# Layer 0 of a four-layer recurrent model: dense experts replaced by experts over gathered tokens

**Trace summary.** One profiled execution on the slowest core, in us unless ns is written; L12 is line 12 of the kernel. 1 busy time (PEld: TensorE's weight loads), 2 busy tenths in 40 slices (PEclk: granted clock), 3 DMA queues, 4 the chain that ended last, 5 costly groups with the idle time before them and its releaser, 6 DMA issues. The chain is left out here.

```text
span 4472.5 us, 65620 instructions
## 1 busy us (share of the span) xinstructions
PE 3023.8 (68%) x22266; PEld 2082.8 (47%) x22266; DVE 2326.8 (52%) x5222; ACT 1525.0 (34%) x2598; POOL 813.9 (18%) x800
## 2 busy tenths in 40 slices
PE   6999526999932314794346299999881537599990
PEld 4555414777720313442145145555571325476790
DVE  5555663111145463499553488888534468412443
ACT  4444112333322000000222188888531332243340
POOL 0000000000018301200134350000025564000015
PEclk9999757999956556897678599999995768699995
DMA  2000000000000022000034110000151000000471
GB/s 102 1 1 0 1 8 10 5 9 9 5 6 29 6 38 39 1 0 0 4 102 145 37 39 1 1 1 1 55 181 37 31 7 1 11 10 4 140 213 60
DMA packets 124861, 150.88 MB, mean 34 GB/s; under 512 B 50012, under 2 KB 95593, under 8 KB 124041
## 3 DMA queue, kind: packets, MB, share of 16 engines
q1 hardware_dynamic: 106584, 107.60, 8.7%
q0 software_dynamic: 18096, 41.06, 2.9%
HBM read 108.23 MB, written 40.37 MB: 33 GB/s over the span
## 5 line engine op out<-in xcount | busy, mean ns | idle before, releaser
L2183 DVE CUSTOM_DVE_ANT_0 decayed_sd<-decayed_sc,decayed_decay 128x512 f32<-128x512 f32 x512 | 331.7, 686 | 86.2 <-PE decayed_sc L2060 86.0
L2138 ACT ACTIVATE decayed_pr<-decayed_sd,decayed_shift 128x512 f32<-128x512 f32 x512 | 338.9, 713 | 49.5 <-DVE decayed_shift L2190 49.3
L668 PEld LDWEIGHTS experts_down<-experts_w,experts_h 128*128 128x128 f32 x2048 | 263.9, 192 | 107.1 <-issue 103.5
L2072 PEld LDWEIGHTS decayed_tr<-all_ident,decayed_pr 128*128 128x128 f32 x2048 | 223.5, 141 | 175.5 <-ACT decayed_pr L2138 101.7
L2072 PE MATMUL decayed_tr<-all_ident,decayed_pr 128*128 128x128 f32 x2048 | 276.9, 278 | 11.0 <-ACT decayed_pt L2145 10.8
L736 DVE SCALAR_TENSOR_TENSOR L0c_G<-experts_down,all_gate,L0c_G 128x128 f32 x256 | 85.5, 351 | 371.1 <-PE experts_down L668 371.1
L441 PE MATMUL experts_up<-experts_xt,experts_w 128*128 128x256 f32 x1140 | 272.0, 386 | 0.0
L702 ACT ACTIVATE experts_h<-experts_up,experts_w 128x512 f32<-128x512 f32 x256 | 175.9, 687 | 281.1 <-PE experts_up L657 279.7
L668 PE MATMUL experts_down<-experts_w,experts_h 128*128 128x128 f32 x2048 | 264.7, 275 | 0.0
L657 PE MATMUL experts_up<-all_XNT,experts_w 128*128 x512 | 258.7, 597 | 5.3 <-DMA experts_w<-in_L_experts 5.3
L198 PE MATMUL norm_turned<-all_ident,norm_xn 128*128 128x128 f32 x128 | 35.7, 434 | 299.6 <-DVE norm_xn L136 299.6
(11 more groups left out here) (468 smaller groups left out, 6377.1 us busy)
## 6 DMA issues: line engine op xcount, KB each, us to landing
experts_w<-in_L_experts SPq DMA_DIRECT2D x78, 384.0 KB, 3.4
experts_w<-in_L_experts SPq DMA_DIRECT2D x43, 579.0 KB, 4.0
experts_tok<-rows_in SPq DMA_DIRECT2D x121, 128.0 KB, 3.4
rows_out<-experts_y POOLq DMA_DIRECT2D x121, 128.0 KB, 3.4
rows_in<-linear_zero SPq DMA_DIRECT2D x43, 128.0 KB, 1.8
experts_w<-in_L_experts SPq DMA_DIRECT2D x8, 514.0 KB, 3.4
experts_b<-in_L_experts_b SPq DMA_DIRECT2D x43, 64.0 KB, 4.2
moe_w<-in_L_moe SPq DMA_DIRECT2D x4, 514.0 KB, 3.5
```

Source lines behind the costliest of these rows:

```text
L668: last = pe.matmul(down[b % 2][:, t * P:(t + 1) * P], h[:, b % 2, f, t * P:(t + 1) * P], w2, start=(f == 0 and t == 0), stop=(f == nf - 1) ...
L2072: last = pe.transpose(tr[u % TURNED][:, t * P:(t + 1) * P], pr[:, u % RING, t * P:(t + 1) * P], m.ident[:, :])
L2138: act.activation(pr[:, u % RING, :], sd[:, u % RING, :], ACT.Exp, bias=shift[:, u % RING:u % RING + 1]).then_inc(exp_ready, 1)
L2183: dve.tensor_tensor_reduce(out=sd[:, u % RING, :], in0=sc[h][:, :], in1=decay[:, qt, :], scale=1.0, scalar=-3.0e38, op0=ALU.mult, op1=ALU. ...
```

**Starting point.**

| | us |
|---|---|
| median of 3 runs | 4465.07 |
| lowest and highest run | 4442.44, 4473.7 |
| profiled execution, its own time | 4474.3 |
| its span in the trace | 4472.5 |
| mean granted TensorE clock over the span | 0.822 |

**Task.**

```python
logits = xf @ router_w + router_b
scores = jax.nn.softmax(logits, axis=-1)
G, idx = jax.lax.top_k(scores.T, K)              # 8 experts, K = 256
toks = xf[idx]
h1 = jax.nn.relu(jnp.einsum('ekh,ehf->ekf', toks, w1) + b1[:, None, :])
eo = jnp.einsum('ekf,efh->ekh', h1, w2) + b2[:, None, :]
contrib = (eo * G[..., None]).reshape(-1, h)
y = jnp.zeros_like(xf).at[idx.reshape(-1)].add(contrib)
```

**Patch.**

`layer_norm_phase` gets two hooks. `norm0` also stores each normalised block into an HBM table `xn_rows` of 4096 rows of 136 floats (128 of the token, 8 for its scores), from SP. `choice` stores the scores there, no longer writes a gate, and goes on after the marks: PE counts marks per tile, DVE turns them into the 2 x 128 token numbers of each expert in `m.CHOSEN`. In `norm0a` POOL first issues 16 gathers (8 experts x 2 halves of 128 rows) into `tok`. A new phase `experts0` (`chosen_phase`) stands before `mlp0` and runs each expert over its 256 gathered tokens; its results `y` stay in SBUF. Beside `mlp0` POOL issues 16 scatters that add `y` to rows of the HBM table `sums`, one expert after the other, and SP then loads `sums` into `m.G`. The table is zeroed by 16 more DMAs in `linear`. `bias0` and the dense `experts0` are gone, and `mix0` follows `norm0b`.

```diff
-def layer_norm_phase(nc, phase, m, src, transposed=None, tokens=None, scale=None, offset=None, extra=None, router=None, n_experts=0, loads=()):
+def layer_norm_phase(nc, phase, m, src, transposed=None, tokens=None, scale=None, offset=None, extra=None, router=None, n_experts=0, loads=(), stored=None, pool_first=None):
...
+            if stored is not None:
+                for n in range(NB):
+                    sp.wait_ge(xn_kept, n + 3)
+                    sp.dma_start(stored[n * 512:(n + 1) * 512, 0:P].rearrange("(t p) d -> p t d", p=P),
+                                 tokens[:, n * TPB:(n + 1) * TPB, :]).then_inc(rows_stored, 16)
+                sp.wait_ge(rows_stored, 16 * NB)
...
                 return
+            if pool_first is not None:
+                pool_first(pool)
             pool.sem_inc(xn_kept, 2)
...
-def expert_phase(nc, phase, m, n_experts, nf, kind, weights, acc, xt, bias=False, first=None, act_fn=None, gate=True):
+def expert_phase(nc, phase, m, n_experts, nf, kind, weights, acc, xt, bias=False, first=None, act_fn=None, gate=True, pool_beside=None, sync_beside=None):
...
+            if sync_beside is not None:
+                sync_beside(sp)
+        @block.gpsimd
+        def _(pool):
+            if pool_beside is not None:
+                pool_beside(pool)
...
+        @block.sync
+        def _(sp):
+            sp.wait_ge(score_ready, 1)
+            sp.dma_start(m.xn_rows[:, P:P + E].rearrange("(t p) e -> p t e", p=P), score[:, :, :]).then_inc(score_stored, 16)
+            sp.wait_ge(score_stored, 16)
...
+            pe.wait_ge(mark_ready, 1)
+            pe.matmul(totals[:, 0:NT * E], m.ones[:, :], flat(mark), start=True, stop=True)
+            pe.matmul(prefix[:, 0:NT * E], m.before[:, :], flat(mark), start=True, stop=True)
+            pe.matmul(count[:, 0:1], m.before[:, :], m.ones[:, 0:1], start=True, stop=True).then_inc(mark_counted, 1)
...
+            for x in range(2):
+                last = pe.transpose(turned[:, x * P:(x + 1) * P], inside[:, 4 * x:4 * x + 4, :].rearrange("p e t -> p (e t)"), m.ident[:, :])
+            last.then_inc(turned_ps, 1)
...
+            for half in range(2):
+                for x in range(2):
+                    at = (half * 2 + x) * P
+                    last = pe.transpose(turned[:, at:at + P], which[:, half, 4 * x:4 * x + 4, :].rearrange("p e t -> p (e t)"), m.ident[:, :])
+            last.then_inc(turned_ps, 1)
...
+            pe.wait_ge(turned_out, 2)
+            for half in range(2):
+                for x in range(2):
+                    for e in range(4):
+                        rows = slice(32 * e, 32 * e + 32)
+                        at = (half * 2 + x) * P
+                        last = pe.matmul(match[:, e, at:at + P], which_t[rows, half, x, :], inside_t[rows, x, :], start=True, stop=True)
+            last.then_inc(matched, 1)
...
-            link(dve.tensor_tensor(mark[:, :, :], mark[:, :, :], within[:, :, :], ALU.add))
-            link(dve.tensor_tensor(m.GATE[:, :, 0:E], mark[:, :, :], score[:, :, :], ALU.mult))
+            dve.tensor_tensor(mark[:, :, :], mark[:, :, :], within[:, :, :], ALU.add).then_inc(mark_ready, 1)
...
+            dve.wait_ge(mark_counted, 1)
+            by_expert = lambda x: x[:, 0:NT * E].rearrange("p (t e) -> p e t", e=E)
+            dve.tensor_tensor(inside[:, :, :], by_expert(prefix), mark[:, :, :].rearrange("p t e -> p e t"), ALU.add).then_inc(which_ready, 1)
...
+            link(dve.tensor_copy(counts[:, :, :], by_expert(totals)))
+            x = counts
+            for n, shift in enumerate((1, 2, 4, 8, 16)):
+                y = sums[n % 2]
+                dve.tensor_copy(y[:, :, 0:shift], x[:, :, 0:shift])
+                link(dve.tensor_tensor(y[:, :, shift:], x[:, :, shift:], x[:, :, 0:NT - shift], ALU.add))
+                x = y
+            upto, earlier = sums[0], sums[1]
...
+            link(dve.tensor_scalar(full[:, 1, :, :], upto[:, :, :], rank[:, 1:2], None, ALU.is_le))
+            dve.tensor_scalar(which[:, :, :, 0:1], full[:, :, :, 0:1], -1.0, 1.0, ALU.mult, ALU.add)
+            dve.tensor_tensor(which[:, :, :, 1:], full[:, :, :, 0:NT - 1], full[:, :, :, 1:], ALU.subtract).then_inc(which_ready, 1)
...
+            dve.wait_ge(matched, 1)
+            four = lambda x, e: x[:, :, :].rearrange("p h (x e) -> p e (h x)", e=4)[:, e, :]
+            for e in range(4):
+                last = dve.tensor_tensor(lower[:, e, :, :], match[:, e, :].rearrange("p (a b) -> p a b", b=P),
+                                         four(left, e).unsqueeze(2).to_broadcast([P, 4, P]), ALU.is_le)
+            link(last)
+            for e in range(4):
+                last = dve.tensor_reduce(four(place, e), lower[:, e, :, :], AX, ALU.add)
+            link(last)
...
+def gather_chosen(pool, m, tok, gathered):
+    for e in range(len(gathered)):
+        for half in range(2):
+            pool.indirect_dma_start(tok[:, e, half, :], None, m.xn_rows, bass.IndirectOffsetOnAxis(m.CHOSEN[:, half, e:e + 1], 0)).then_inc(gathered[e], 16)
+def add_chosen(pool, m, y, n_experts, added):
+    for e in range(n_experts):
+        if e > 0:
+            pool.wait_ge(added, 16 * 2 * e)
+        for half in range(2):
+            pool.indirect_dma_start(m.sums, bass.IndirectOffsetOnAxis(m.CHOSEN[:, half, e:e + 1], 0), y[:, e, half, :], None,
+                                    compute_op=ALU.add).then_inc(added, 16)
+def fetch_sums(sp, m, n_experts, added, collected):
+    sp.wait_ge(added, 16 * 2 * n_experts)
+    sp.dma_start(m.G[:, :, :], m.sums.rearrange("(t p) d -> p t d", p=P)).then_inc(collected, 16)
+    sp.wait_ge(collected, 16)
...
+def chosen_phase(nc, phase, m, n_experts, nf, weights, down_bias, act_fn, tok, y, gathered):
+    E = n_experts
+    width = 2 * nf * P + nf
+    RING, BANKS = 3, 4
+    HALF = 2 * P
...
+            for e in range(E):
+                if e >= RING:
+                    sp.wait_ge(down_ready, e - RING + 1)
+                sp.dma_start(w[:, e % RING, :], weights[e:e + 1, :, :].rearrange("e p n -> p (e n)")).then_inc(w_loaded[e % RING], 16)
...
+            def turn(e):
+                pe.wait_ge(gathered[e], 32)
...
+                for half in range(2):
+                    last = pe.transpose(turned[e % 2][:, half * P:(half + 1) * P], tok[:, e, half, 0:P], m.ident[:, :])
+                last.then_inc(turned_ready, 1)
...
+            def up_blocks(e):
+                pe.wait_ge(w_loaded[e % RING], 16 * (e // RING + 1))
+                pe.wait_ge(xt_ready, e + 1)
...
+                    pe.matmul(up[i % BANKS][:, 0:HALF], w[:, e % RING, f * P:(f + 1) * P], xt[:, e % 2, :], start=True, stop=True).then_inc(up_ready, 1)
...
+                    pe.wait_ge(h_ready, e * nf + f + 1)
+                    for half in range(2):
+                        last = pe.matmul(down[e % 2][:, half * P:(half + 1) * P], h[:, e % 2, f, half * P:(half + 1) * P],
+                                         w[:, e % RING, (nf + f) * P:(nf + f + 1) * P],
+                                         start=(f == 0 and half == 0), stop=(f == nf - 1), skip_group_check=True)
...
+            turn(0)
+            for e in range(E):
+                up_blocks(e)
+                if e + 1 < E:
+                    turn(e + 1)
+                if e >= 1:
+                    down_blocks(e - 1)
+            down_blocks(E - 1)
...
+        def _(dve):
+            dve.wait_ge(b2_loaded, 16)
+            for e in range(E):
+                dve.wait_ge(down_ready, e + 1)
+                dve.tensor_tensor(y[:, e, :, :], down[e % 2][:, 0:HALF].rearrange("p (h d) -> p h d", d=P),
+                                  b2[:, e, :].unsqueeze(1).to_broadcast([P, 2, P]), ALU.add).then_inc(y_step, 1)
+                dve.wait_ge(y_step, e + 1)
+                dve.wait_ge(gathered[e], 32)
+                dve.tensor_tensor(y[:, e, :, :], y[:, e, :, :], tok[:, e, :, P + e:P + e + 1].to_broadcast([P, 2, P]), ALU.mult).then_inc(y_ready, 1)
...
                 sp.dma_start(m.rows_in[j * SLOTS:(j + 1) * SLOTS, :].rearrange("(p s) d -> p (s d)", p=P), zero[:, :]).then_inc(zeroed, 16)
-            sp.wait_ge(zeroed, 16 * blocks_of_slots(12))
+            for j in range(NT * P // SLOTS):
+                sp.dma_start(m.sums[j * SLOTS:(j + 1) * SLOTS, :].rearrange("(p s) d -> p (s d)", p=P), zero[:, :]).then_inc(zeroed, 16)
+            sp.wait_ge(zeroed, 16 * (blocks_of_slots(12) + NT * P // SLOTS))
...
-            nc, "norm0", m, m.X, m.XNT, m.S, router=d["L0_router"], n_experts=8, loads=loads))
+            nc, "norm0", m, m.X, m.XNT, m.S, router=d["L0_router"], n_experts=8, loads=loads, stored=m.xn_rows))
         expert_choice_phase(nc, "choice", m, 8, BATCH * SEQ // 16)
-        with Scope(nc, "L0b") as a:
+        with Scope(nc, "L0") as a:
             rows, xt = a.sb("rows", [P, 5, P]), a.sb("xt", [P, NT * P])
+            tok, y = a.sb("tok", [P, 8, 2, P + 8]), a.sb("y", [P, 8, 2, P])
```

(15 more changed lines are left out.)

82 lines of the change are left out of this document (80 added, 2 removed).

**Forecast.** The dense experts0 was taken to be bound by TensorE at its upper clock. Terms -482.2 + 24.3 + 0.3 + 5.4 + 40 = -412 took the profiled 4474.3 to 4062, forecast as 4060 us, range 4025 to 4110.

**After the run.** New time over old: 0.9075, so faster.

The changed kernel took 4054.32 us (median of four runs, 4024.7 to 4063.32), the kernel before 4454.72 in the same comparison (4442.44 to 4473.7). The ratio is 0.9075, 95% interval 0.9016 to 0.9133. I had said 4060, with 4025 to 4110 as the range. The forecast case holds: faster, by the size named, and the work added beside `mlp0` costs nothing.

What follows compares the result with a forecast made beforehand.

Steps and rivals of the forecast that it cites:

- The forecast case: Whole kernel: the terms hold as summed, giving 4060 us; chance 0.62.
- bias0 and dense experts0 removed: Layer 0: the removed stretch from bias0's begin to mix0's is worth its whole length, 482.2 us.
- choice: New chain of PE, DVE and ACT after the marks adds 24.3 us, bounds 17 (16 products nearly free) and 34.
- norm0a: 16 gathers ahead of POOL's copies delay block 2: +5.4 us, upper bound 21.5.
- experts0, new: New phase before mlp0: eight experts at 3.75 us each plus loads, clock warm-up and hand-overs, +40 us, no weight stall.
- The rival that gathers are held: In norm0a DVE holds the gathers: +16 over the term, 4076 us; chance 0.12.
- Beside `mlp0`: Eight scatter steps of 4.7 us (3.7 to 6.2), then the load of sums: 50 of 64 us, so 0 added.
- Row 8: Trace row cited in the prediction: a layer 1 scatter took 49.28 us, ending when DVE's unbroken stream did.
- the chain did not outlast `mlp0`: Rival: the scatter chain outlasts mlp0; at 10 us a step +28, 4088 us; chance 0.12.
- the new experts had a mean granted clock of 0.87: Rival: new experts run at 1.2 GHz or wait for weights, +28, 4088 us; chance 0.12.
- the dense work is gone: Rival: dense work stays or PE still waits on it; answered no, since the diff drops the call.
- no scatter of the chain was held: Rival, slower than before: every indirect DMA held 49.28 us, +737, about 4800 us; chance 0.01.

Runs made afterwards that it cites:

- dense_left_out: Kernel before with only bias0 and the dense experts0 removed and G set to zero, none of the new work: 3991.3 us.
- match_order: Changed kernel with choice's 16 products ordered four in a row on the same 32 partitions: products 5.13 us in place of 2.09; profiled execution 4018.1 us.
- late_starts: Changed kernel plus 16 phases of 16 gathers beside a DVE stream, POOL starting 0 to 11 memsets late: six phases had one gather of 20.66 or 27.8 us.
- gathers_beside: Changed kernel plus six phases, each 16 gathers beside nothing or one kind of DVE stream: 0.96 us a gather alone, 1.28 beside tensor_scalar.
- gathers_spread: Changed kernel with ten gathers ahead of POOL's first addition in norm0a and two after each of the first three: norm0a 42.6 us, profiled execution 4054.29 us.
- chain_alone: Changed kernel with the adding scatters and the fetch of sums in a phase of their own between mlp0 and norm0b: 4090.93 us, ratio to before 0.9139.
- before_one_kind: Kernel before, with layer 1's convolution making its first tap by scalar_tensor_tensor in place of tensor_scalar: 4437.63 us, ratio 0.9910.
- after_again: Changed kernel unchanged, timed and profiled again: median 4041.8 us of six, ratio 0.9022.

**Why the prediction was right, and which terms were off.**

By its own terms, from the edges above (what a phase became longer, forecast and measured):

| term | forecast | measured |
|---|---|---|
| bias0 and dense experts0 removed | -482.2 | -482.2 (482.1 in dense_left_out) |
| up to choice's start | +0.3 | +0.4 |
| choice | +24.3 | +17.3 |
| L0rows | 0 | -2.2 |
| norm0a | +5.4 | +7.6 |
| experts0, new | +40 | +40.9 |
| mlp0, norm0b, mix0 | 0 | -0.2 |
| sum | -412 | -418.5 |

- **Choice** is the term that was mis-sized most: the 16 products over 32 partitions cost 2.1 us, not 7.5. I took the pace of products that all use the same 8 partitions (16 records, so the 8 products that I counted and not the 16 that the head of the earlier trace rows says), while the new ones go round four groups and run beside each other (match_order). It came out at my lower bound of 17, which was just this case. The rest, comparisons and scan, was near: 4.9 for four comparisons and four reductions against 5.5.
- **norm0a**: right in mechanism, 2.2 too small. Block 2 starts 23.2 us after the phase, not 21.4: POOL's first gather goes out 0.7 late and takes 1.14, and two gathers beside L143 take 1.28 and 1.45. The rival that gathers are held was worth 16 more; it did not happen here, but a hold of gathers is real (late_starts), and my reason against it, that other scatters had run beside DVE too, was no reason: in late_starts up to eleven gathers run beside DVE at 1.0 to 1.5 us before one is held.
- **Trainium skill** (SBUF — State Buffer, section "Who interferes with whom"). Its rule, that a two-port DVE instruction locks GpSimd out of their shared ports while it lasts, agrees with gathers_beside in direction: 1.28 us a gather beside tensor_scalar, 0.97 beside tensor_tensor, 0.96 alone. The Trainium skill counts copies among the instructions that can enter such a mode, and beside copies a gather takes only 1.09. I had worked out 2 or 3 us for norm0a by the rule; the two gathers beside L143 cost 0.9 together. Held until the stream's end, 20 to 49 us, is more than the rule gives, and the runs decide.
- **experts0**: 0.6 more from the load to the first product, and one wait of 0.58 for weights (at 696.39, the fifth expert), where I had taken none and bounded five. The clock was up by the second expert; its stay at the lower level (granted clock 0.51) for one more expert in gathers_spread cost about 2.
- **Beside mlp0**: a step is 5.4 us, inside my 3.7 to 6.2 and above the 4.7 that I took; chain and fetch end after 53 of 63 us instead of 50. The zero holds, and chain_alone shows its size: 56 us.
- **L0rows** shortened by 2.2 us for the same five loads, 9.0 to 6.7. I had no term for it, and no run was made for it. It is no accident of one execution: 8.6 in before_one_kind and 7.7 in dense_left_out, 6.5 to 7.0 in four traces with the new layer 0. Why is open.
- **The total** is where the working had a gap. I anchored the sum in an execution with the long scatter, so 4062 is the time of the changed kernel with it (4053 to 4063 in the first comparison); without it the time is 4019 to 4028, at and under the low end of my range. That three of the first four times had it, going by the times, and so put the median at 4054, was luck; after_again's median is 4041.8. Row 8 was in my hand as a risk for the gathers, and I did not ask whether it comes back in every execution of either kernel. A forecast for the median should have said so.

The rivals: the chain did not outlast `mlp0`; the new experts had a mean granted clock of 0.87, at the upper level from the second expert on, and one short wait for weights; the dense work is gone; no scatter of the chain was held, and none is over 1.63 us in the profile after.

**What to carry to other kernels.**

An accumulating scatter chain hides well beside a phase in which PE works and POOL and DVE rest: count 5.4 us for a pair that must land before the next, and show the cover's size by taking it away once. If a kernel's times fall in two groups, look for one long instruction in a profile of either group before comparing versions by their medians; here POOL issued indirect DMAs beside a long DVE stream that mixed tensor_scalar with scalar_tensor_tensor, and making the stream of one kind took 39 us off the kernel before, whose times went from two groups (4434 to 4447 and 4465 to 4488) to one of 4428 to 4440. Loads that a phase waits for at its start are worth moving beside other work: here the moves gave 20.0 of the 23 us expected, and the rest went to DVE's tensor_scalar, slower beside POOL's addition and gathers together.

**What the hardware did that was not expected.**

- One indirect DMA issue on POOL was held 20 to 49 us until DVE's stream ended. It began 0.50 to 0.52 us into a row of scalar_tensor_tensor, behind an issue of 1.5 us that began 0.09 to 0.13 us ahead of a tensor_scalar. In late_starts six of twelve start offsets did it; other issues with the same offset took 1.1 and were followed by no hold. Without tensor_scalar in the stream it was never seen: three traces, and 17 times of which none is in an upper group. What in the chip waits, and what sets it off, is open.
- Products over 32 partitions that go round four groups of partitions, each with its own part of PSUM: 16 in 2.1 us; four in a row on the same group and part: 5.1.
- An accumulating scatter's issue takes POOL 1.55 us where a plain one takes 0.97, and from the issue's start to its landing it is 3.2 us (median of 16, profile after) where a plain one has 2.2, adding in HBM included.
- DVE's tensor_scalar on 128x128, four of them: 1.15 us with POOL idle, 1.11 beside gathers alone, 2.06 beside POOL's tensor_tensor, up to 2.80 with gathers as well.
